# ScalarE instead of VectorE makes the scaled high parts of the projection and output weights

**Trace summary.** How to read it: one execution, slowest core, us unless ns; L and a number is a source line. 1 busy time by engine, 2 the same in 40 slices (tenths; PEclk the granted TensorE clock), 3 DMA queues, 4 the chain that set the end, 5 groups by cost and what they waited for, 6 DMA issues and landing times. The chain is left out here.

```text
span 569.3 us, 12628 instructions; the slowest of 8 cores (566.2 to 569.3 us)
## 1 busy us (share of the span) xinstructions
PE 505.8 (89%) x4437; PEld 357.7 (63%) x4437; DVE 487.0 (86%) x1249; ACT 357.8 (63%) x909; POOL 299.4 (53%) x348
## 2 busy tenths in 40 slices
PE   1967488799899999999999999999999999999985
PEld 1945354655568666866667666866686667666654
DVE  3879888879698999989998999899999999977653
ACT  2167477469564975777585876587567757755331
POOL 8657255324952685338733784276534654483432
PEclk9859668979899999999999999999999999999999
DMA  8664020000001200030002100120000000100000
GB/s 243 194 170 139 1 86 0 23 1 2 2 1 37 93 1 2 12 116 3 1 1 80 50 1 2 38 93 1 2 22 22 2 2 1 43 2 1 32 13 24
DMA packets 9734, 22.20 MB, mean 39 GB/s; under 512 B 1382, under 2 KB 4582, under 8 KB 9672
## 3 DMA queue, kind: packets, MB, share of 16 engines
q1 hardware_dynamic: 9672, 21.41, 12.1%
HBM read 16.59 MB, written 2.41 MB: 33 GB/s over the span
## 5 line engine op out<-in xcount | busy, mean ns | idle before, releaser
L575 POOL TENSOR_TENSOR resth_lo<-fh,resth_hi 128x8 f16<-128x8 f32 x96 | 28.6, 297 | 118.2 <-ACT fh_hi L775 118.0
L577 POOL TENSOR_TENSOR fh_lo<-fh,fh_hi 128x384 f16<-128x384 f32 x96 | 88.9, 926 | 0.0
L1014 DVE SCALAR_TENSOR_TENSOR conv<-xpad,cols,conv 128x392 f32<-128x392 f32 x96 | 82.9, 866 | 2.3
L767 ACT ACTIVATE ft<-gate 128x392 f32<-128x392 f32 x96 | 47.2, 492 | 55.6 <-PE gate L1548 53.9
L1566 PE MATMUL down<-down_hi,fh_hi 128*128 128x192 f16 x288 | 71.4, 248 | 9.4 <-DVE acc L1241 8.8
L1218 DVE SCALAR_TENSOR_TENSOR ft<-ft,gate 128x392 f32<-128x392 f32 x96 | 53.5, 557 | 23.0 <-ACT ft L767 22.6
L1568 PE MATMUL down<-down_hi,fh_lo 128*128 128x192 f16 x288 | 70.9, 246 | 0.0
L1567 PE MATMUL down<-down_lo,fh_hi 128*128 128x192 f16 x288 | 70.9, 246 | 0.0
L1227 DVE TENSOR_TENSOR fh<-ft,up 128x392 f32<-128x392 f32 x96 | 52.6, 548 | 0.5
L775 ACT ACTIVATE fh_hi<-fh 128x384 f16<-128x384 f32 x96 | 49.3, 514 | 0.0
L1324 PE MATMUL mix<-tok_hi,pat_hi 128*98 128x192 f16 x192 | 36.1, 254 | 14.8 <-ACT pat_hi L603 11.8
(11 more groups left out here) (298 smaller groups left out, 1768.3 us busy)
## 6 DMA issues: line engine op xcount, KB each, us to landing
patches<-in_patches SPq DMA_DIRECT2D x16, 588.0 KB, 5.6
out<-acc SPq DMA_DIRECT2D x8, 288.0 KB, 2.1
ft<-in_experts_gate SPq DMA_DIRECT2D x2, 384.0 KB, 3.2
fh<-in_experts_up SPq DMA_DIRECT2D x2, 384.0 KB, 3.8
acc<-h SPq DMA_DIRECT2D x8, 73.5 KB
conv<-in_tok_w SPq DMA_DIRECT2D x1, 576.0 KB, 4.2
y<-in_out_weights SPq DMA_DIRECT2D x1, 576.0 KB, 12.4
zb<-in_w SPq DMA_DIRECT2D x1, 547.0 KB, 9.6
```

Source lines behind the costliest of these rows:

```text
L577: gp.tensor_tensor(fh_lo[:, e % 2, k, :], fh[:, (t - 1) % 2, 0:MAIN], fh_hi[:, e % 2, k, :], ALU.subtract).then_inc(flo_ready.sem, 1)
L767: A(ft[:, t % 2, :], gate_ps[t % 2][:, 0:T], ACT.Tanh, scale=0.5).then_inc(ft_ready.sem, 1)
L1014: ins = V.scalar_tensor_tensor(out, xpad[:, k, :, tap:tap + TOKENS], col["conv_w"][:, TAPS * k + tap:TAPS * k + tap + 1], out, ALU.mult, A ...
```

**Starting point.**

| | before |
|---|---|
| median of 3 runs | 570.76 us (570.04 to 572.63) |
| profiled execution, its own time | 571.32 us |
| span of the profiled core (slowest of 8) | 569.3 us |
| spans of the 8 cores | 566.2 to 569.3 us |
| PE busy | 505.8 us (89%) |
| DVE busy | 487.0 us (86%) |
| ACT busy | 357.8 us (63%) |
| POOL busy | 299.4 us (53%) |
| PE / DVE / ACT busy, 0 to 12 us | 0.24 / 2.50 / 3.65 us |
| PE / DVE / ACT busy, 12 to 22 us | 8.53 / 9.93 / 2.63 us |
| PE / DVE / ACT busy, 22 to 35 us | 9.31 / 8.96 / 4.21 us |
| PE / DVE / ACT busy, 35 to 50 us | 12.36 / 12.48 / 10.54 us |

**Task.**

```python
h = patches @ W.T + b + pos
x = layernorm(h)
x_norm = layernorm(x) * ln_w + ln_b
zxbcdt = x_norm @ in_proj_w
z, xBC, dt = split(zxbcdt)                    # xBC: conv of 4 taps, then silu
y = scan(...) + xh * D
y = y * silu(z)
y = y * rsqrt(mean(y * y) + eps) * rms_w
y = y @ out_proj_w
gate = sigmoid(x_norm @ gate_w + gate_b)
h = h + x + (y * gate) @ out_w + out_b
h = h + shared_expert(layernorm(h)) + top2_of_3_experts(layernorm(h))
```

**Change tried.** The two scaled casts of the projection weights and the four of the output weights are done by ScalarE, as Identity with a scale, in new steps `wproj` and `wout` of its own. The factors are both made in VectorE's `wproj`. VectorE's casts become waits for the new semaphores. The low parts stay on VectorE. The schedule is not touched, so ScalarE has `wproj` as its first step of the walk and `wout` between `piece4` and `ta`.

```diff
+            def split_w1(g):
+                act.wait_ge(s_w1, 32)
+                act.wait_ge(scales_ready, 2)
+                A(w1a_hi[:, :], w1a_raw, ACT.Identity, scale=lnw_scaled[:, 0:1]).then_inc(w1_hi, 1)
+                A(w1b_hi[:, :], w1b_raw, ACT.Identity, scale=lnw_scaled[:, 1:2]).then_inc(w1_hi, 1)
+
+            def split_outw(g):
+                act.wait_ge(s_outw, 16)
+                act.wait_ge(scales_ready, 2)
+                for k in range(NI):
+                    part = slice(k * MODEL, (k + 1) * MODEL)
+                    A(outw_hi[:, part], outw_raw[:, part], ACT.Identity, scale=rms_scaled[:, k:k + 1]).then_inc(outw_hi_done, 1)
+                part = slice(NI * MODEL, OUTW)
+                A(outw_hi[:, part], outw_raw[:, part], ACT.Identity, scale=OSCALE).then_inc(outw_hi_done, 1)
...
-            steps = {"bias": decay_rates, "xn1": xn1, ...
+            steps = {"bias": decay_rates, "wproj": split_w1, "wout": split_outw, "xn1": xn1, ...
...
@@ VectorE, split_w1
-                V.tensor_scalar(lnw_scaled[:, :], lnw, WSCALE, None, ALU.mult).then_inc(prep.mark(), 1)
-                V.tensor_scalar(w1a_hi[:, :], w1a_raw, lnw[:, 0:1], WSCALE, ALU.mult, ALU.mult).then_inc(prep.mark(), 1)
-                V.tensor_scalar(w1b_hi[:, :], w1b_raw, lnw[:, 1:2], WSCALE, ALU.mult, ALU.mult).then_inc(prep.mark(), 1)
+                V.tensor_scalar(lnw_scaled[:, :], lnw, WSCALE, None, ALU.mult).then_inc(scales_ready, 1)
+                V.tensor_scalar(rms_scaled[:, :], col["rms_w"], OSCALE, None, ALU.mult).then_inc(scales_ready, 1)
...
+                dve.wait_ge(scales_ready, 2)
+                dve.wait_ge(w1_hi, 1)
                 V.scalar_tensor_tensor(w1a_lo[:, :], w1a_raw, lnw_scaled[:, 0:1], w1a_hi[:, :], ALU.mult,
                                        ALU.subtract).then_inc(prep.mark(), 1)
+                dve.wait_ge(w1_hi, 2)
                 V.scalar_tensor_tensor(w1b_lo[0:KB, :], w1b_raw[0:KB], lnw_scaled[0:KB, 1:2], w1b_hi[0:KB, :], ALU.mult,
                                        ALU.subtract).then_inc(w1_split, 1)
...
@@ VectorE, split_outw
                 dve.wait_ge(s_outw, 16)
-                V.tensor_scalar(rms_scaled[:, :], col["rms_w"], OSCALE, None, ALU.mult).then_inc(prep.mark(), 1)
-                dve.wait_ge(s_prep, prep.now())
-                for k in range(NI):
-                    part = slice(k * MODEL, (k + 1) * MODEL)
-                    V.tensor_scalar(outw_hi[:, part], outw_raw[:, part], rms_scaled[:, k:k + 1], None, ALU.mult).then_inc(prep.mark(), 1)
+                dve.wait_ge(outw_hi_done, NI + 1)
                 part = slice(NI * MODEL, OUTW)
-                V.tensor_scalar(outw_hi[:, part], outw_raw[:, part], OSCALE, None, ALU.mult).then_inc(prep.mark(), 1)
-                dve.wait_ge(s_prep, prep.now())
```

More of the change, by code:

```diff
@@ L336, in build @@
         tok_split, w1_split, outw_split = sem("embedding_split"), sem("projection_weights_split"), sem("output_weights_split")
+        scales_ready, w1_hi, outw_hi_done = sem("weight_scales_ready"), sem("projection_weights_hi"), sem("output_weights_hi")
         bias_products, aneg_exp, bias_ready = sem("bias_products"), sem("decay_rates_exp"), sem("biases_ready")
@@ L793, in decay_rates @@
                 act.wait_ge(bias_ready, 1)
-            steps = {"bias": decay_rates, "xn1": xn1, "xn2": xn2, "ta": ta, "tb": tb, "t2a": t2a, "t2b": t2b, "soft0": soft,
+            steps = {"bias": decay_rates, "wproj": split_w1, "wout": split_outw, "xn1": xn1, "xn2": xn2, "ta": ta, "tb": tb, "t2a": t2a, "t2b": t2b, "soft0": soft,
                      "route": route_exp, "split": split_hi, "gate": lambda g: [gated_high(g, k) for k in range(2)],
```

**Predicted.** The prediction took the first 40 us, where every group-0 step follows another, as shifting the whole program unless a later wait absorbs it. It added 3.2 us of delay to 570.8 for 574.0 us, range 571.5 to 575.8.

**Effect.** The kernel now needs 0.74% more time.

| | before | after |
|---|---|---|
| median, 5 runs each | 571.14 us | 576.40 us |
| lowest to highest | 570.04 to 572.63 us | 574.65 to 576.97 us |
| after / before, 95% interval | | 1.0074 [1.0056, 1.0092] |
| profiled execution, its own time | 571.32 us | 574.65 us |
| spans of the 8 cores | 566.2 to 569.3 us | 570.0 to 572.9 us |

The kernel is slower by 0.74%, which is 4.2 us (3.2 to 5.3 by the interval; the two medians differ by 5.3, at its upper end). On average over the cores the span grew by the same amount: 567.5 to 571.7 us, my mean of the eight spans of each profiled execution.

What follows compares the result with a forecast made beforehand.

Steps and rivals of the forecast that it cites:

- The projection casts are worth nothing either way: Projection weights, early prologue: casts fit ScalarE's idle time, about 15.9 to 18.3 us; VectorE's next steps wait until 29.78.
- The gain of 0.3 us: VectorE's projection-weight step: it may win 0.3 us without its casts, ahead of the wait for TensorE's bias products.
- ScalarE's output casts begin at 34.03 us and take 2.1 us: Output weights: ScalarE's casts follow two expert pieces, so VectorE starts the remainders at about 36.1 instead of 31.98 us.
- The remainders take 1.8 us: VectorE before the projection input's low part: remainders 1.8 us, dhalf 0.2 to 1.4; low part 2.9 to 4.1 later.
- 3.2 us of a delay of 2.9 to 4.1 reach the end: From the low part to the kernel's end: dt product, softplus and all projections wait, adding 3.2 us to 570.8.
- later waits absorb the delay: After the prologue: delay absorbed, VectorE wins 0.3 us, about 570.5 us; no own chance, within 0.5% had 0.40.

**Why the prediction was right in its course and short in one term.**

The main cause of the slowdown of 4.2 us (576.4 us, ratio 1.0074 [1.0056, 1.0092]) is the place of ScalarE's four output-weight casts in its order. They stand behind the normalised rows and two expert pieces, and VectorE has to wait for them before it can make the remainders (the low parts of the output weights) and then the low part of the projections' input, on which all of group 0's projections wait. That low part started at 40.1 us instead of 35.1, on average over the cores; 4.2 us of this are the later start of the remainders (36.13 for 31.94). With the same casts on the same engine, moved into the idle time ahead of its bias step, it started at 34.6 us and the kernel took 570.8 us (ratio 0.9988 [0.9975, 1.0001]).

The forecast was 574.0 us, 3.2 above before, and the direction and the path were right. The median of 576.4 us lies above the range of 571.5 to 575.8, while the ratio on the 570.8 us of before gives 575.0 (574.0 to 576.0), mostly inside it. Point by point:

- *The projection casts are worth nothing either way*, because VectorE's next steps wait for TensorE's bias products until 29.8 us. Right. With them alone on ScalarE the ratio was 0.9996 [0.9984, 1.0008]. Under the full change the step behind the bias products began at 29.96 us for 29.74 on average, and in the kernel with the output casts moved earlier, which has the same projection casts, at 29.76. The gain of 0.3 us in front of it was there: from the start of VectorE's step to the first low part of these weights it was 1.65 us for 1.90 on the core read. It was lost in the wait for the bias products. In that execution the step itself began later, after a wait for the weights' load (16.43 for 15.74 us).
- *ScalarE's output casts begin at 34.03 us and take 2.1 us, so the remainders begin at about 36.1.* Right in sum: 36.13 on average, in part by luck, as two errors met. The casts began later, at 34.33 on average (34.62 on the core read, one of two with a wait of about 0.4 us for the second piece's load), and they were shorter, 1.61 us from the first to the next instruction. I had priced 192 columns by the normalised rows, which read a scale and a bias per partition, where the casts read a scale alone. The Trainium skill (ScalarE: Activation LUTs, section "ACT is a hardware spline evaluator") gives 186 ns and 0.833 ns a column for an instruction with immediates, and 93 ns for each per-partition operand. By that rule, as an estimate, a cast of 192 columns is 439 ns and one of 576 is 666 ns, and the trace agrees: 0.67 us for the latter.
- *The remainders take 1.8 us, and dhalf (half of a constant, three columns) 0.2 to 1.4 more, so the low part begins at 38.1 to 39.3.* This is the step that was mis-sized. From the start of the remainders to the low part it was 4.0 us on average, not 2.0 to 3.2. The later start moved the remainders under GpSimd's subtractions for expert pieces 4 and 5, and they waited for these: one of 192 columns took 1789 ns instead of 408. With GpSimd's two subtractions held until the split was done, the stretch took 1.86 us, and the kernel was 1.8 us above before (0.7 to 2.9) where the full change is 4.2 (3.2 to 5.3). So this contention makes up 2.1 us of the stretch. Not all of it is new: before, dhalf took 1.49 us where it takes 0.17 undisturbed, because GpSimd's subtraction of piece 3 ran at the same time, and the stretch was 3.2 us. Against before the contention therefore added 0.8 us to the delay of 5.0. That long dhalf was the sign in the trace before; the forecast counted it as dhalf's own wait and did not carry it over to the remainders.
- *3.2 us of a delay of 2.9 to 4.1 reach the end.* Too small, for the delay was: it was 5.0 us, and the loss 4.2. The share, for which the forecast gave no working, can only be told roughly: the ratios give 4.2 us of 5.0 (3.2 to 5.3), 3.9 of 4.9 with the output casts alone on ScalarE (2.9 to 5.0) and 1.8 of 2.5 with GpSimd held back (0.7 to 2.9). In the profiled executions the last store was 4.2, 5.5 and 2.0 us later than before. Whether anything takes up part of the delay is not shown.
- *Against it: later waits absorb the delay, and the time is about 570.5 us.* They did not. The first group's store was 4.5 us later on average and the last 4.2.

The Trainium skill (SBUF — State Buffer, section "SBUF: two separate sides") describes VectorE and GpSimd as sharing a pair of ports under "an **exclusive lock**, not a bandwidth split", which also takes in VectorE instructions with two inputs in SBUF against a GpSimd instruction that reads SBUF. This trace agrees: the remainder that was held ended 0.2 us after GpSimd's subtraction (39.87 and 39.65 us), and GpSimd's own instruction took 1.70 us as against 1.63 and 1.64.

**What to carry to other kernels.**

When work moves to another engine, its new place in that engine's in-order list decides, not the busy shares: find the idle time in which its inputs are already there (here 22 to 30 us on ScalarE) and put it there, ahead of what someone waits for. A delayed VectorE instruction must be priced again against what GpSimd runs at its new time; an odd long duration of a tiny instruction in the old trace is the hint. In a prologue where every step hangs on the one before, count most of a delay as arriving at the end, as it did here.

**What the runs showed of the hardware.**

Contention between VectorE and GpSimd is recorded as busy time of VectorE and not as idle time: 1789 ns for an instruction that takes 408 to 414 ns undisturbed. So the list of waits doesn't show it; a comparison of the shortest and longest duration of one line does, or of one instruction between two kernels (0.17 and 1.49 us for three columns).

It goes the other way too. Before, GpSimd's first subtraction for the expert pieces started at 19.18 us, while VectorE made a low part of the projection weights in its usual 1.34 us (18.91 to 20.25). GpSimd's instruction took 2.57 us, where the next two of its size took 1.64.
